# Layer 0 of a four-layer graph network in one pass over its 49 tiles: own rows and gathered rows accumulate in the same PSUM region

## The edit

The two loops become one with a lead of two tiles: in iteration `t` TensorE does the own step of tile `t`, the transposes of gathered tile `t-1`, and the products with gathered tile `t-2`, which go on accumulating in the PSUM region (one of four) where bias and own products of that tile lie. VectorE adds `x` and this region in one operation; ScalarE no longer copies own results to SBUF. The four regions and the two for the gathered transposes reuse banks of the one-hot sums, so the loop begins after the chunk numbers are there; no own step is left between the one-hot steps. GpSimd takes turns batch by batch between chunks and rows, VectorE runs two `find` ahead in place of five, and ScalarE normalises all 50 tiles before its first copy.

```diff
-STEP_BIAS, STEP_PACK, STEP_MEANS, STEP_SCALES, STEP_OWN = 3, 6, 9, 17, 19
+STEP_BIAS, STEP_PACK, STEP_MEANS, STEP_SCALES = 3, 6, 9, 17
-FIRST, EACH, PUT, FINDS = 14, 6, 10, 5
+PUT, FINDS, LEAD = 10, 2, 2
...
-        res = scratch(2 * D).rearrange("p (u d) -> p u d", u=2)
+        lastT = scratch(4 * P).rearrange("p (u k q) -> p u k q", u=2, k=2)
+        pr, pt2 = [psO[0], psO[1], pw, pp[0]], pp[1:3]
...
-                for n in range(2):
-                    packed_edges(n, *batches[n])
+                packed_edges(0, *batches[0])
                 for q in put:
                     pool.wait_ge(q, 16)
-                last_rows(0, *batches[0])
-                packed_edges(2, *batches[2])
-                last_rows(1, *batches[1])
-                for n in range(3, len(batches)):
-                    packed_edges(n, *batches[n])
-                for n in range(2, len(batches)):
-                    last_rows(n, *batches[n])
+                for n, (a, b) in enumerate(batches):
+                    if n + 1 < len(batches):
+                        packed_edges(n + 1, *batches[n + 1])
+                    last_rows(n, a, b)
...
                 def add_rows(t):
-                    u, x = t % 2, tile_of(X, t)
+                    x = tile_of(X, t)
                     v.wait_ge(products, t + 1)
-                    chain(v.tensor_tensor(res[:, u, :], psO[u][:, 0:D], tile_of(Hh, t), ALU.add))
-                    v.tensor_tensor(x, x, res[:, u, :], ALU.add).then_inc(added, 1)
+                    v.tensor_tensor(x, x, pr[t % 4][:, 0:D], ALU.add).then_inc(added, 1)
...
-                def own_rows(t):
-                    act.wait_ge(own_products, t + 1)
-                    act.wait_ge(put[t // PUT], 16)
-                    act.copy(tile_of(Hh, t), psO[t % 2][:, 0:D]).then_inc(own_done, 1)
-
-                for t in range(FIRST):
-                    own_norm(t)
-                for t in range(RT):
-                    own_copy(t)
-                    if t > 0:
-                        own_rows(t - 1)
-                    for k in range(FIRST + EACH * t, min(FIRST + EACH * (t + 1), NT)):
-                        own_norm(k)
-                own_rows(RT - 1)
-                for t in range(RT):
+                def last_copy(t):
                     act.wait_ge(turned, t + 1)
                     wait(act, products, t - 1)
-                    act.copy(flat(rowsT[:, t % 2, :, :]), pt[t % 2][:, 0:D]).then_inc(copied, 1)
+                    act.copy(flat(lastT[:, t % 2, :, :]), pt2[t % 2][:, 0:D]).then_inc(copied, 1)
+
+                for t in range(NT):
+                    own_norm(t)
+                for t in range(RT + LEAD):
+                    if t < RT:
+                        own_copy(t)
+                    if t >= LEAD:
+                        last_copy(t - LEAD)
...
                     pe.wait_ge(own_copied, t + 1)
-                    wait(pe, own_done, t - 1)
-                    pe.matmul(psO[t % 2][:, 0:D], one[:, :], bias3[:, :], start=True, stop=False)
+                    wait(pe, added, t - 3)
+                    pe.matmul(pr[t % 4][:, 0:D], one[:, :], bias3[:, :], start=True, stop=False)
...
-                    if j >= STEP_OWN:
-                        own_step(j - STEP_OWN)
...
-                for t in range(GR - STEP_OWN, RT):
-                    own_step(t)
-                turn_rows(0)
-                pe.wait_ge(own_done, RT)
-                for t in range(RT):
-                    if t + 1 < RT:
-                        turn_rows(t + 1)
+                def last_step(t):
                     pe.wait_ge(copied, t + 1)
-                    wait(pe, added, t - 1)
                     for k in range(2):
-                        last = pe.matmul(psO[t % 2][:, 0:D], rowsT[:, t % 2, k, :], wT[:, 2 + k, :], start=(k == 0),
+                        last = pe.matmul(pr[t % 4][:, 0:D], lastT[:, t % 2, k, :], wT[:, 2 + k, :], start=False,
                                          stop=(k == 1))
                     last.then_inc(products, 1)
+
+                pe.wait_ge(ready, 1)
+                for t in range(RT + LEAD):
+                    if t < RT:
+                        own_step(t)
+                    if t + 1 >= LEAD and t + 1 - LEAD < RT:
+                        turn_rows(t + 1 - LEAD)
+                    if t >= LEAD:
+                        last_step(t - LEAD)
```

More of the change, by code:

```diff
@@ L533, in own_step @@
                     pe.wait_ge(own_copied, t + 1)
-                    wait(pe, own_done, t - 1)
-                    pe.matmul(psO[t % 2][:, 0:D], one[:, :], bias3[:, :], start=True, stop=False)
+                    wait(pe, added, t - 3)
+                    pe.matmul(pr[t % 4][:, 0:D], one[:, :], bias3[:, :], start=True, stop=False)
                     for k in range(2):
-                        last = pe.matmul(psO[t % 2][:, 0:D], rowsT[:, t % 2, k, :], wT[:, k, :], start=False,
-                                         stop=(k == 1))
+                        last = pe.matmul(pr[t % 4][:, 0:D], rowsT[:, t % 2, k, :], wT[:, k, :], start=False, stop=False)
                     last.then_inc(own_products, 1)
@@ L558, in turn_rows @@
                     for k in range(2):
-                        last = pe.transpose(pt[t % 2][:, k * P:(k + 1) * P], ag[:, t % AG, k * P:(k + 1) * P], ident[:, :])
+                        last = pe.transpose(pt2[t % 2][:, k * P:(k + 1) * P], ag[:, t % AG, k * P:(k + 1) * P], ident[:, :])
                     last.then_inc(turned, 1)
-                for t in range(GR - STEP_OWN, RT):
-                    own_step(t)
-                turn_rows(0)
-                pe.wait_ge(own_done, RT)
-                for t in range(RT):
-                    if t + 1 < RT:
-                        turn_rows(t + 1)
+                def last_step(t):
                     pe.wait_ge(copied, t + 1)
-                    wait(pe, added, t - 1)
                     for k in range(2):
-                        last = pe.matmul(psO[t % 2][:, 0:D], rowsT[:, t % 2, k, :], wT[:, 2 + k, :], start=(k == 0),
+                        last = pe.matmul(pr[t % 4][:, 0:D], lastT[:, t % 2, k, :], wT[:, 2 + k, :], start=False,
                                          stop=(k == 1))
                     last.then_inc(products, 1)
+                pe.wait_ge(ready, 1)
[6 more added lines that the diff above has]
+                        last_step(t - LEAD)
 class Scales:
```

## The computation

```python
h = maximum(layernorm(x), 0)
agg = zeros_like(h).at[src].set(h[dst])      # the last edge into a row wins
x = x + concatenate((h, agg), axis=-1) @ L0_W.T + L0_b
```

## Baseline

| what | value |
|---|---|
| time, median of 3 runs | 4201.65 us (4200.47 to 4201.66) |
| the profiled execution: its time, its span | 4203.68 us, 4201.9 us |
| mean granted TensorE clock of the execution | 0.787 |
| busy over the span | TensorE 77%, VectorE 68%, ScalarE 36%, GpSimd 64% |
| last one-hot product (L546) starts | 135.1 us |
| chunk numbers cast (L418, x1) | 140.5 us |
| first fetch of chunks (L314) | 141.1 us |
| products of own rows (L537), first and last start | 104.3 and 195.8 us |
| gather of rows (L322), issue to landing, median | 2.7 us |
| ScalarE's normalised rows (L614, x50), first and last start | 93.9 and 126.2 us |
| last bn_stats of layer 0 (L442) starts | 286.7 us |

### Profiler output for the unedited kernel

How to read it: one execution, slowest core, us unless ns; L and a number is a source line. 1 busy time by engine, 2 the same in 40 slices (tenths; PEclk the granted TensorE clock), 3 DMA queues, 4 the chain that set the end, 5 groups by cost and what they waited for, 6 DMA issues and landing times. The chain is left out here.

```text
span 4201.9 us, 62752 instructions
## 1 busy us (share of the span) xinstructions
PE 3245.1 (77%) x10704; PEld 1857.3 (44%) x10705; DVE 2839.7 (68%) x7709; ACT 1504.0 (36%) x4137; POOL 2690.9 (64%) x2872
## 2 busy tenths in 40 slices
PE   3889996777777777657777777776977888888887
PEld 2554443444444444334444444444744443344443
DVE  8586545666666666667887888888955555555555
ACT  5423332222222222266777777776610000000000
POOL 0541115777777777677777777774057777777776
PEclk9989998887888887867777677677977677776767
DMA  2234443333333333344444444442133333333333
GB/s 96 93 122 157 161 160 120 110 111 112 110 112 112 110 111 112 97 138 132 138 132 137 138 131 138 138 132 77 42 96 110 110 111 110 111 111 109 111 110 99
DMA packets 201757, 490.36 MB, mean 117 GB/s; under 512 B 53712, under 2 KB 93382, under 8 KB 201598
## 3 DMA queue, kind: packets, MB, share of 16 engines
q0 software_dynamic: 133568, 366.25, 28.9%
q1 hardware_dynamic: 68030, 122.52, 8.1%
HBM read 407.91 MB, written 86.00 MB: 118 GB/s over the span
## 5 line engine op out<-in xcount | busy, mean ns | idle before, releaser
L1813 DVE TENSOR_TENSOR b_sums<-b_sums,a_ps 128x256 f32 x1764 | 741.6, 420 | 563.7 <-PE a_ps L1820 548.5
L1779 POOL DMA_INDIRECT Hh<-rel_t,a_r_idx x882 | 838.0, 950 | 324.9 <-issue 237.3
L1779 POOL DMA_INDIRECT a_G<-m_t,a_r_idx x882 | 838.0, 950 | 303.8 <-issue 246.5
L1379 POOL DMA_INDIRECT Hh<-z_t,at_r_idx x882 | 837.2, 949 | 270.1 <-issue 253.8
L1820 PE MATMUL a_ps<-a_G,a_S 128*128 128x256 f32 x1764 | 811.0, 567 | 209.4 <-DVE a_S L1805 84.9
L1820 PE MATMUL a_ps<-Hh,a_S 128*128 128x256 f32 x1764 | 695.0, 494 | 306.4 <-issue 119.3
L1693 PE MATMUL at_ps<-Hh,at_S 128*128 128x260 f32 x1764 | 767.6, 563 | 171.3 <-DVE b_sums L1523 111.8
L1820 PEld LDWEIGHTS a_ps<-a_G,a_S 128*128 128x128 f32 x1764 | 377.9, 259 | 612.3 <-DVE a_S L1805 279.7
L1820 PEld LDWEIGHTS a_ps<-Hh,a_S 128*128 128x128 f32 x1764 | 335.9, 228 | 615.9 <-issue 265.2
L1693 PEld LDWEIGHTS at_ps<-Hh,at_S 128*128 128x128 f32 x1764 | 367.6, 257 | 328.0 <-DVE Hh L1513 109.5
L1523 DVE TENSOR_TENSOR b_sums<-b_sums,at_ps 128x260 f32 x882 | 373.7, 424 | 117.9 <-DVE b_sums L1523 46.0
(11 more groups left out here) (382 smaller groups left out, 3817.5 us busy)
## 6 DMA issues: line engine op xcount, KB each, us to landing
rel_t<-t_o SPq DMA_DIRECT2D x98, 512.0 KB, 2.6
at_drow<-item_ldst_d SPq DMA_DIRECT2D x49, 576.0 KB
Hh<-rel_t,a_r_idx POOLq DMA_INDIRECT x882, 2.7
Hh<-z_t,at_r_idx POOLq DMA_INDIRECT x882
a_G<-m_t,a_r_idx POOLq DMA_INDIRECT x882, 2.7
z_t<-a_o SPq DMA_DIRECT2D x49, 132.0 KB, 1.9
h_d<-Hh SPq DMA_DIRECT2D x5, 1280.0 KB, 5.2
m_t<-t_o SPq DMA_DIRECT2D x49, 128.0 KB, 1.7
```

The costliest lines, as they stand in the source:

```text
L1379: pool.indirect_dma_start(out=G[:, b, k, :], out_offset=None, in_=env["z_t"][:, :], in_offset=bass.IndirectOffsetOnAxis(ap=r_idx[:, b, k:k ...
L1779: pool.indirect_dma_start(out=self.G[:, k, :], out_offset=None, in_=self.table[:, :], in_offset=bass.IndirectOffsetOnAxis(ap=self.r_idx[:, ...
L1813: v.tensor_tensor(to, to, self.ps[k % NS][:, :], ALU.add).then_inc(self.added, 1)
```

## Timing with the edit

The edit cost 3.8% of the run time.

| what | before | after |
|---|---|---|
| time, median | 4201.65 us | 4364.01 us (4362.4 to 4367.99) |
| ratio to the kernel before | | 1.0385, 95% interval 1.0372 to 1.0397 |
| span of the profiled execution | 4201.9 us | 4361.0 us |
| first fetch of chunks in layer 0 | 141.1 us | 138.8 us |
| last bn_stats of layer 0 starts | 286.7 us | 293.6 us |

Of the 159.1 us in span, 7 us arise in layer 0 (9 us if counted from the first fetch of chunks: 145.6 us before, 154.8 us after), 2 to 3 us more up to layer 2, and 150.5 us inside the attention loop of layer 2 (22 rounds, each two groups of 18 chunks of edges), which the diff does not touch. What follows takes 1 us less.

A forecast was written before the change was run, and what follows sets the result against it. TensorE, with GpSimd's indirect DMAs, bounds layer 0: from 161.5 us, 134.3 less 3 us gives 292.8; finds 5 and clock 2 make near 300. With a shorter tail, 14 us later: 4216 us, range 4205 to 4225.

The forecast's parts named there:

- what lies behind layer 0 stays as it was: Layers behind layer 0: no term given for them; the sum ended with layer 0 ending 14 us later.
- Own steps move behind the chunk numbers, 18 us onto the path.: TensorE, layer 0 after 141 us: own work there grows from 55 to 73 us, 18 us more.
- Two tiles of lead, then a stop until the first gathered rows land at 161.5 us.: TensorE, layer 0: stops after two own steps near 144 us until gathered rows land, 17.5 us of new waiting.
- The merged loop needs 2.74 us a tile, the two loops' 1.49 and 1.25 us added.: TensorE, layer 0: none of its work goes away, so 49 tiles take 134 us.
- A find holds up TensorE by 1 us in five of them, 5 us.: Layer 0: a find holds VectorE 5.5 us; with four regions TensorE's own step waits about 1 us in five finds.
- The clock costs 2 us.: TensorE, layer 0: the clock that drops in the idle time costs another 2 us.
- The rival: Layer 0: merged instructions overlap better, GpSimd's last gather at 266.7 us ends it, 4189 us; chance of faster 0.05.

## Afterwards

### Why the prediction was wrong

The prediction said 4216 us, slower by 0.34%: 14 us lost in layer 0 and nothing elsewhere. The direction was right, the size was not: 4364 us, slower by 3.85%. Nearly all of that comes from layer 2, which the prediction left out, so the direction of the whole says little for it; only the 7 us of layer 0 (9 us from the first fetch of chunks on) speak for it.

**The main cause of the measured outcome: VectorE's attention loop in layer 2 came to lie across four instruction packets instead of three, and was fetched anew at each of its 21 branches back.** The change takes 49 instructions out of VectorE's program in layer 0; the loop of 270 instructions moved from place 1461 to 1412, and its first instruction became the last of a packet of 128. At each branch back VectorE then stood still for 6.7 us on the mean (141.4 us in all ahead of the product behind the branch, against 3.8 us of this kind before) while packets came in one after the other, and the rounds went from 45.4 to 52.5 us: 150.5 of the 159.1 us in span. Some 138 of them are this stall itself; the other 13 were traced to no single wait; they went away with it. With 50 small memsets put ahead of the loop, which give VectorE's code its old place, the changed kernel took 4212.8 us (1.0023 times the kernel before, 1.0014 to 1.0033); with 9 of them, which move the loop by 8 instructions, it took 4210.9 us (one run); and the kernel before, with layer 0 untouched and its loop moved by 79 instructions to the same place in a packet, took 4366.2 us (one run). The Trainium skill (Runtime: NRT & Kernel Launch, Instruction fetch mechanics) says that a taken branch whose target isn't in the current window of instruction memory forces a fetch by DMA before execution can go on. The trace agrees: 6.7 us at each branch back, 87 packets from 1949 to 2849 us where there were none. The same section of the Trainium skill has blocks of 16 KiB (256 instructions), two to a window. Here VectorE's unit was 8 KB (1.02 MB in 124 packets); moving the loop by 128 instructions, half such a block, from the changed kernel's place kept it slow; and with blocks of 256 instructions no place of their boundaries parts the loops that were fetched from those that stayed. The measurement decides.

**The step that failed: that what lies behind layer 0 stays as it was.** The sum of the prediction ended where layer 0 ended, and it took the later layers as the same code, which they are; their place in the instruction stream was not in it. Neither the chain of waits nor the busy times of before show it: a loop that just fits leaves no row. It could have been asked, since the instruction queue of the kernel before already moved five packets in each round of layer 1's loop, and none in layer 2's.

**The terms for layer 0**, said to be 14 us in all, came to 7 us, or 9 us counted from the first fetch of chunks:

- *Own steps move behind the chunk numbers, 18 us onto the path.* Right in kind; the 18 us alone were not measured. The first fetch came at 138.8 instead of 141.1 us, which hid a part of the loss. That is no gain of the change: near 30 us, ahead of every step that the change moves, VectorE waited 1.3 us for the bias where it had waited 4.2 us, and in four other profiled executions it waited 1.6 to 2.9 us.
- *Two tiles of lead, then a stop until the first gathered rows land at 161.5 us.* Right: TensorE waited once, for 14.8 us where 17.5 were forecast, to 159.4 us, earlier by those 2 us.
- *The merged loop needs 2.74 us a tile, the two loops' 1.49 and 1.25 us added.* Too much: 2.57 us. The products start 0.22 us after the transposes of a gathered tile, where they followed after 0.31 us in the old loop. Over 49 tiles that is 8 us, the largest error here.
- *A find holds up TensorE by 1 us in five of them, 5 us.* Too small: five waits of 1.6 us, 7.9 us in all.
- *The clock costs 2 us.* Right. The granted clock was 0.63 from 145 to 155 us, with TensorE idle, 0.50 (the lower level, 1.2 GHz) over the first work behind the wait, from 159.4 to 164 us, and 1.00 (2.4 GHz) from 165 us on. The iteration from 159.85 to 164.66 us took 4.81 us where one at 1.00 took 2.57: 2.2 us.

Together: 159.4 us, 49 x 2.57 us less the 3 us already done, 7.9 us of waits and 2 us for the clock make 292.2 us; the last product started at 292.7 us. With the old place of VectorE's code restored the kernel was 0.23% (0.14 to 0.33) slower than before, where 0.34% had been forecast; Its last bn_stats of layer 0 came at 295.6 instead of 293.6 us; 1.6 of these 2 us are again the wait for the bias (2.9 instead of 1.3 us), and the 50 memsets took 1.0 us of time in which VectorE waited for the first chunks. That this lies near the forecast is in part luck, as errors went against each other: 8 us too many in the loop, 3 us too few in the waits. With 9 memsets the span was 7.2 us above that of the kernel before.

**The rival**, that GpSimd's chain would end layer 0 and the kernel be faster at 4189 us, did not come: its last gather started at 273.1 us, 20 us ahead of the end, and TensorE set the pace.

**Why the same refetching is free in layers 1 and 3.** In layer 2 VectorE was busy 724 of 900 us before, and TensorE waited for its sums (88.8 us before, 180.4 us after, 1949 to 2849 us). In a stretch of 700 us of layer 3 it was busy 400 and 398 us; there VectorE waited for TensorE's products (236.0 us before, 197.4 us after), and the fetches, 3 to 4 us at a branch, went into such waits: rounds of 67.8 and 67.6 us. Layer 1 shows it with the kernel otherwise the same: in the kernel before its loop is fetched anew in each round, and with 41 memsets ahead, which move the code by 40 instructions, it is not. From 660 to 1790 us VectorE's "issue" waits ahead of its `a_S` operation fell from 96.7 us (longest 5.1) to 45.8 us (longest 2.1), its waits for TensorE's products rose from 172.4 to 208.9 us, and a round took 67.7 and 67.9 us. That the refetching costs these loops nothing is measured; that the slack is the reason is read from the waits, no run took the slack away.

### What to carry to other kernels

Compare the packets of the instruction queue and the "issue" idle time at loop branches whenever code ahead of a loop grows or shrinks: a change can win or lose 150 us in a part that it does not touch, and it is then judged by its padding, not by its merit. By the count of packets here (128 instructions each, three stay, four do not), a body of up to 3 x 128 - 127 = 257 instructions would stay wherever it starts; the bodies measured have 270 to 362. A longer one of a busy engine is placed by counted padding. When two loops are merged, ask what they did in the shadow of another engine before: here some 18 us of own steps (the forecast's figure) had been free.

### What the runs showed of the hardware that was not expected

- VectorE's instructions came in packets of 8 KB, 128 instructions (126 to 128 by the 18 cases). A loop that lay in three of them ran without fetching, in 8 cases; one in four fetched five packets a round, in 10 cases (three loops in each of six kernels). Why four did not stay is not shown.
- What it cost: 6.7 us at a branch back in layer 2 with the start at the end of a packet (waits of 4.4 and 2.5 us one after the other, on the mean), 7.4 us in the kernel before moved to that place. In layers 1 and 3, where a fetched loop starts at least 22 instructions ahead of its packet's end, there was a wait of 2.7 to 3.5 us at the branch, on the mean, and nothing measurable in the rounds. No run has the attention loop in four packets with its start elsewhere, so how much of the difference is the place and how much the slack stays open.
- A second instruction queue (q8) moved 35 packets of 16 KB in every run, none of them while the loops of layers 1 and 2 went round: the size of a packet is not the same for all queues.
- In the changed kernel the instruction queue's 298 packets took 0.2% of the DMA engines' time: its share says nothing of what it costs.
